# Norm, router, scatter and routed bias of the first layer put into one stage of a graph transformer kernel

### Which function is being tuned?

```python
def _L0_ffn_ref(x, router_w, router_b, expert_w, expert_b):
    E, K = (8, 2)
    scores = jnp.einsum('bsh,eh->bse', x, router_w) + router_b
    probs = jax.nn.softmax(scores, axis=-1)
    top_probs, expert_ids = jax.lax.top_k(probs, K)
    y = jnp.einsum('bsh,edh->bsed', x, expert_w) + expert_b
    out_k = jnp.take_along_axis(y, expert_ids[..., None], axis=2)
    w = top_probs / (jnp.sum(top_probs, axis=-1, keepdims=True) + 1e-09)
    out = jnp.einsum('bsk,bskh->bsh', w, out_k)
    return out
```

### Which lines change?

The calls of norm_stage, router_stage and scatter_stage of the first layer are replaced by one call of a new function, routed_front_stage. It is one block, so the two stage boundaries between the three are gone.

All loads (router_w, router_b, expert_b) are asked for at its start. The norm is as before, but DVE signals each scaling with the semaphore scaled. PE takes the scores of a tile when the column chunk in which that tile ends is scaled. Scores go to bank 6, counts to bank 7.

The turns of k.nT move: seven of the ten tiles are turned behind the scores, while the choice goes on, and three behind the turning of comb. They use three banks (3 to 5) in place of eight. ACT copies three tiles, then waits for the choice and takes the exponentials, copies four more, lays out combT, and copies the last three.

In DVE's stream the one-hot rows and their sum come before the weights, and comb is made behind the weights. PE's order is counts first, then comb. DVE does not wait for the counts until comb's sum is written. The chain from the counts to k.slot is as before.

comb is no longer stored to memory and loaded again: the bias matmuls read combT. The bias is computed behind the last turns, in banks 0 to 5. POOL waits for k.slot by a semaphore, and then issues the 20 indirect stores as before.

The diff, cut to its core (what is left out are the buffers, the means, variances, squares and roots, which are those of norm_stage, and parts of the choice that are those of router_stage, in the same order):

```diff
+def routed_front_stage(k, E, NG, rw_dram, rb_dram, eb_dram, rows_dram):
...
+    SCORES, COUNTS, TURN, COMB = 6, 7, 3, 0
+    RT = 3
+    FIRST, HALFWAY = 3, 7
...
+        with nc.Block() as block:
+            @block.sync
+            def _(sp):
+                sp.dma_start(rw[:], rw_dram).then_inc(w_in, 16)
+                sp.dma_start(rb[:], rb_dram.partition_broadcast(NT)).then_inc(w_in, 16)
+                sp.dma_start(eb[:], eb_dram).then_inc(w_in, 16)
...
+                def scores(t):
+                    pe.wait_ge(scaled, FC * ((NT * (t + 1) - 1) // CW + 1))
+                    for f in range(FC):
+                        mm = nc.tensor.matmul(ps[0:NT, SCORES, E * t:E * t + E], k.nT[:, f, tile_cols(t)], rw[:, f, :],
+                                              start=(f == 0), stop=(f == FC - 1))
+                    return mm
+
+                def turn(t):
+                    for h in range(2):
+                        n = 2 * t + h
+                        if n >= RT:
+                            pe.wait_ge(copied, n - RT + 1)
+                        for f in range(3):
+                            mm = nc.tensor.transpose(ps[0:NT, TURN + n % RT, P * f:P * f + P], k.nT[:, 3 * h + f, tile_cols(t)],
+                                                     k.ident[:])
+                        mm.then_inc(turned, 1)
+
+                means(0)
+                means(1)
+                variances(0)
+                means(2)
+                variances(1)
+                variances(2)
+                pe.wait_ge(w_in, 48)
+                for t in range(TILES):
+                    mm = scores(t)
+                mm.then_inc(done, 1)
+                for t in range(HALFWAY):
+                    turn(t)
+                pe.wait_ge(cum, 1)
+                pe.wait_ge(consts, 4)
+                both = hot[:, 2].rearrange("p t e -> p (t e)")
+                nc.tensor.matmul(ps[0:NT, COUNTS, 0:TILES * E], before[:], both, start=True, stop=True)
+                nc.tensor.matmul(ps[0:NT, COUNTS, TILES * E:2 * TILES * E], k.ones[0:NT, 0:NT], both,
+                                 start=True, stop=True).then_inc(counted, 1)
+                pe.wait_ge(comb_done, 1)
+                for t in range(TILES):
+                    mm = nc.tensor.transpose(ps[0:E, COMB + t // 4, NT * (t % 4):NT * (t % 4) + NT], comb[:, 0, t, :],
+                                             k.ident[0:NT, 0:NT])
+                mm.then_inc(comb_turned, 1)
+                for t in range(HALFWAY, TILES):
+                    turn(t)
+                pe.wait_ge(laid, 2)
+                pe.wait_ge(copied, 2 * TILES)
+                for o in range(FC):
+                    if o >= 2:
+                        pe.wait_ge(out, o - 1)
+                    for c in range(CH):
+                        mm = nc.tensor.matmul(ps[:, 3 * (o % 2) + c, 0:CW], eb[:, P * o:P * o + P], combT[:, cols(c)],
+                                              start=True, stop=True)
+                    mm.then_inc(bias_done, 1)
...
+                def copy(t):
+                    for n in (2 * t, 2 * t + 1):
+                        act.wait_ge(turned, n + 1)
+                        nc.scalar.activation(node[:, t, HALF * (n % 2):HALF * (n % 2) + HALF], ps[0:NT, TURN + n % RT, 0:HALF],
+                                             ACT.Copy).then_inc(copied, 1)
+
+                squares(0)
+                squares(1)
+                roots(0)
+                squares(2)
+                roots(1)
+                roots(2)
+                for t in range(FIRST):
+                    copy(t)
+                act.wait_ge(neg, 1)
+                nc.scalar.activation(ex_sb[:], ex_sb[:], ACT.Exp)
+                nc.scalar.activation(tmp[:, 1, :], tmp[:, 0, :], ACT.Exp).then_inc(ex, 1)
+                for t in range(FIRST, HALFWAY):
+                    copy(t)
+                act.wait_ge(comb_turned, 1)
+                nc.scalar.activation(combT[:, 0:1000].rearrange("p (b n) -> p b n", b=2), ps[0:E, COMB:COMB + 2, 0:500],
+                                     ACT.Copy).then_inc(laid, 1)
+                nc.scalar.activation(combT[:, 1000:T], ps[0:E, COMB + 2, 0:250], ACT.Copy).then_inc(laid, 1)
+                for t in range(HALFWAY, TILES):
+                    copy(t)
...
+                pool.wait_ge(slots, 1)
+                for t in range(TILES):
+                    pool.wait_ge(copied, 2 * t + 2)
+                    for j in range(2):
+                        pool.indirect_dma_start(rows_dram, bass.IndirectOffsetOnAxis(ap=k.slot[:, j, t:t + 1], axis=0),
+                                                node[:, t, :], None).then_inc(sent, 16)
+                pool.wait_ge(sent, 16 * 2 * TILES)
...
+                def scale(c):
+                    dve.wait_ge(root, c + 1)
+                    nc.vector.reciprocal(r[:, c, :], r[:, c, :]).then_inc(rec, 1)
+                    dve.wait_ge(rec, c + 1)
+                    for f in range(FC):
+                        nc.vector.tensor_tensor(k.nT[:, f, cols(c)], k.nT[:, f, cols(c)], r[:, c, :], ALU.mult).then_inc(scaled, 1)
...
+                scale(2)
+                ch.step(nc.vector.memset(combT[:, T:TP], 0.0))
+                ch.step(nc.vector.memset(carry[:, 0, :], 0.0))
+                ch.step(nc.vector.memset(start[:, 0:1], 0.0))
+                dve.wait_ge(done, 1)
+                dve.wait_ge(w_in, 48)
+                ch.then(nc.vector.tensor_tensor(sc[:], ps[0:NT, SCORES, 0:TILES * E].rearrange("p (t e) -> p t e", t=TILES),
+                                                rb[:].unsqueeze(1).broadcast_to([NT, TILES, E]), ALU.add))
+                for t in range(TILES):
...
+                nc.vector.tensor_tensor(tmp[:, 0, :], top[:, :, 1], top[:, :, 0], ALU.subtract).then_inc(neg, 1)
+                ch.then(nc.vector.tensor_copy(idf[:], idx[:]))
+                for t in range(TILES):
+                    for j in range(2):
+                        ch.step(nc.vector.tensor_scalar(hot[:, j, t, :], k.index16[0:NT, 0:E], idf[:, t, j:j + 1], None, ALU.is_equal))
+                ch.wait()
+                nc.vector.tensor_tensor(hot[:, 2], hot[:, 0], hot[:, 1], ALU.add).then_inc(cum, 1)
+                dve.wait_ge(ex, 1)
+                ch.then(nc.vector.tensor_reduce(tmp[:, 2, :], ex_sb[:], AX_X, ALU.add))
+                ch.then(nc.vector.reciprocal(tmp[:, 3, :], tmp[:, 2, :]))
...
+                ch.step(nc.vector.tensor_copy(k.weight[:], pr[:]))
+                for t in range(TILES):
+                    for j in range(2):
+                        ch.step(nc.vector.tensor_scalar(comb[:, j, t, :], k.index16[0:NT, 0:E], idf[:, t, j:j + 1],
+                                                        pr[:, t, j:j + 1], ALU.is_equal, ALU.mult))
+                ch.wait()
+                nc.vector.tensor_tensor(comb[:, 0, :, :], comb[:, 0, :, :], comb[:, 1, :, :], ALU.add).then_inc(comb_done, 1)
+                dve.wait_ge(counted, 1)
+                for t in range(TILES):
+                    ch.then(nc.vector.tensor_tensor(carry[:, t + 1, :], carry[:, t, :], ps[0:NT, COUNTS, E * (TILES + t):E * (TILES + t) + E], ALU.add))
+                ch.step(nc.vector.tensor_tensor(over[:], carry[:, TILES, :].unsqueeze(2).broadcast_to([NT, E, TILES]),
+                                                thr[:].unsqueeze(1).broadcast_to([NT, E, TILES]), ALU.is_gt))
+                ch.then(nc.vector.tensor_tensor(pos[:], ps[0:NT, COUNTS, 0:TILES * E].rearrange("p (t e) -> p t e", e=E),
...
+                nc.vector.tensor_copy(k.slot[:], row[:]).then_inc(slots, 1)
+                for o in range(FC):
+                    dve.wait_ge(bias_done, o + 1)
+                    g = 3 * (o % 2)
+                    xo = k.xT[:, o, :].rearrange("p (c n) -> p c n", c=CH)
+                    nc.vector.tensor_tensor(xo, xo, ps[:, g:g + CH, 0:CW], ALU.add).then_inc(out, 1)
         k.counts_dram = nc.dram_tensor("counts_keep", (NT, CH, TILES, CW), I16, kind="Internal").ap()
-        comb0 = nc.dram_tensor("comb0", (8, TP), F32, kind="Internal").ap()
         hw_dram = nc.dram_tensor("h1_projected", (4, NT, TILES, 512), F32, kind="Internal").ap()
...
             mix_project_stage(k, a["L0_out"], a["L0_bias"], a["xT"])
-        norm_stage(k, "ln1")
-        router_stage(k, "r0", 8, a["L0_router_w"], a["L0_router_b"], True, comb0, NG0)
-        scatter_stage(k, "s0", rows, a["L0_expert_b"], comb0)
+        routed_front_stage(k, 8, NG0, a["L0_router_w"], a["L0_router_b"], a["L0_expert_b"], rows)
         block_stage(k, "e0", NG0, 8, a["L0_experts"], rows)
         combine_stage(k, "c0", rows)
```

123 lines of the change are left out of this document (added).

### What does the profiler show before the change?

The page is one execution under the profiler, slowest core; times in us unless marked ns, Lnnn a source line. Parts: engine busy times, 40 slices in busy tenths (PEclk is TensorE's granted clock), DMA queues, the critical chain, the costliest instruction groups (busy, mean ns, idle before and its releaser), DMA issues. The chain is left out here.

```text
span 3141.3 us, 32212 instructions
## 1 busy us (share of the span) xinstructions
PE 2653.1 (84%) x11643; PEld 2027.9 (65%) x11643; DVE 1639.6 (52%) x2470; ACT 881.9 (28%) x1208; POOL 258.6 (8%) x251
## 2 busy tenths in 40 slices
PE   4996988989569957999899969999796895993994
PEld 3995554588459937956587745555695454863883
DVE  4348885632538754133327258887313735314995
ACT  3100012021137713201222234442212301213882
POOL 0000000000030030000000023332000400002003
PEclk9999998999669968978899989999897896996996
DMA  5300004320079932100113251200523000108996
GB/s 154 142 21 9 8 20 139 111 110 1 2 258 420 378 104 86 32 14 14 70 62 110 74 133 55 66 33 30 149 66 80 1 0 4 58 14 296 418 418 222
DMA packets 118537, 344.00 MB, mean 110 GB/s; under 512 B 43556, under 2 KB 55741, under 8 KB 109621
## 3 DMA queue, kind: packets, MB, share of 16 engines
q1 hardware_dynamic: 82100, 266.75, 23.9%
q10 hardware_dynamic: 18400, 44.85, 3.8%
q0 software_dynamic: 17920, 30.81, 3.7%
HBM read 257.82 MB, written 84.47 MB: 109 GB/s over the span
## 5 line engine op out<-in xcount | busy, mean ns | idle before, releaser
L2288 PE MATMUL ps<-g_p,g_h 125*128 125x418 f32 x960 | 341.3, 516 | 25.5 <-DVE g_p L2386 25.5
L2288 PEld LDWEIGHTS ps<-g_p,g_h 125*128 125x128 f32 x960 | 182.6, 190 | 182.0 <-issue 182.0
L1205 PE MATMUL ps<-e_wh,e_xh 128*128 128x384 f32 (+1 forms) x456 | 168.3, 369 | 0.4 <-DVE e_wl L1363 0.4
L1205 PE MATMUL ps<-e_wh,e_xl 128*128 128x384 f32 (+1 forms) x456 | 163.6, 359 | 0.0
L1205 PE MATMUL ps<-e_wl,e_xh 128*128 128x384 f32 (+1 forms) x456 | 163.5, 359 | 0.0
L1567 DVE TENSOR_TENSOR e_wl<-e_w,e_wh 128x1536 fp32r<-128x1536 f32 x84 | 145.1, 1753 | 11.9 <-ACT e_wh L1516 11.7
L2525 PE MATMUL ps<-g_p,normed 125*128 125x418 f32 x360 | 130.2, 523 | 17.4 <-DVE g_p L2638 17.4
L1363 DVE TENSOR_TENSOR e_wl<-e_w,e_wh 128x2304 fp32r<-128x2304 f32 x48 | 122.6, 2559 | 35.5 <-ACT e_wh L1327 35.4
L2379 DVE SCALAR_TENSOR_TENSOR ps<-g_rows,g_logits,normed 125x418 f32<-125x418 f32 x120 | 127.5, 1071 | 22.3 <-ACT normed L2309 10.5
L1205 PE MATMUL ps<-w_hi,h_hi 128*125 128x384 f32 (+1 forms) x320 | 110.3, 345 | 25.9 <-DVE w_lo L2797 15.7
L558 PE MATMUL ps<-hot_src,hot_dst 125*125 125x418 f16 x588 | 125.6, 368 | 3.7 <-DVE hot_dst L502 3.6
(11 more groups left out here) (453 smaller groups left out, 5841.7 us busy)
## 6 DMA issues: line engine op xcount, KB each, us to landing
e_w<-in_L_experts SPq DMA_DIRECT2D x84, 768.0 KB, 10.3
e_w<-in_L_experts SPq DMA_DIRECT2D x48, 1152.0 KB, 9.9
e_x<-expert_rows SPq DMA_DIRECT2D x52, 384.0 KB, 11.1
expert_rows<-e_y ACTq DMA_DIRECT2D x52, 384.0 KB, 7.0
expert_rows<-la_zeros ACTq DMA_DIRECT2D x9, 1536.0 KB, 14.1
wa_w<-in_L_W SPq DMA_DIRECT2D x16, 768.0 KB, 4.5
h<-normed SPq DMA_DIRECT2D x48, 209.0 KB, 1.9
h_tile<-h SPq DMA_DIRECT2D x10, 1000.0 KB, 5.5
```

Source lines behind the costliest of these rows:

```text
L1205: mm = nc.tensor.matmul(out, lhs[a], rhs[b], start=(start and m == 0), stop=(stop and m == 2))
L2288: mm = nc.tensor.matmul(ps[:, f, 0:CW], h_sb[:, i % 2, t, P * f:P * f + P], pr[:, n % 2, t, :], start=(t == 0), stop=(t == TILES - 1))
```

### What were the times without the change?

| | |
|---|---|
| runs | 3147.97, 3137.21, 3149.17 us; median 3147.97 |
| profiled execution, its own time | 3143.14 us |
| its span, first to last instruction | 3141.3 us |
| PE busy | 84% of the span |
| DVE busy | 52% |
| ACT busy | 28% |
| POOL busy | 8% |
| mean granted TensorE clock | 0.90 of full speed |

### Did it help?

Faster: a run takes 0.58% less time than it did.

| | before | after |
|---|---|---|
| median | 3145.33 us (8 runs, 3137.21 to 3149.17) | 3127.26 us (8 runs, 3121.06 to 3133.94) |
| profiled execution, its own time | 3143.14 us | 3127.17 us |
| its span | 3141.3 us | 3125.3 us |

The ratio is 0.9942, 95% interval 0.9927 to 0.9956: 18.1 us faster by the medians, where 21 were forecast, and 3127.3 in place of 3123, inside the range. A later comparison of the same two programs is in line: 0.9944 (0.9927 to 0.9960), medians 3126.97 (6 runs) and 3146.83 (11 runs).

The account below looks back on a forecast made before the run. No engine is full: the chain of scores, choice, slots, 20 indirect stores and their landing bounds the stretch. Gains of 15.6 + 3.0 + 2.5 = 21.1 us give 3123 us, likeliest case 3116 to 3130, with A and B 3110 to 3135.

Parts of the forecast that it names:

- Norm kept, scores from 797.5, half clock after 801.3: PE's scores start after chunk 0's scaling, mostly at half clock, and end at 822.1 against 837.70: 15.6 us gained.
- Rival A: PE's clock holds through the scores: they gain 22.2 us in place of 15.6, total 27.7, 3117 us; chance 0.14.
- Choice, 3.0: DVE's chain from scores to slots loses its waits for PE and Exp: 23.2 us becomes 20.2, 3.0 gained.
- rival B: Node turns through PE and ACT hold the counts; slots come 6.6 us later, gain 14.5, 3130 us; chance 0.11.
- Slot to first store, 2.5: With tile 0 already copied, POOL waits for slots alone: 2.9 us becomes 0.4, 2.5 gained.
- Rival C: Scores start only when the last chunk is scaled: gain 7.6 us, 3137 us; chance 0.05.
- Rival D: POOL's store issues stretch beside other engines' work; at a doubled pitch of 3.0, 8.8 us slower, 3153 us; chance 0.04.
- The sum: Scores, choice and slot to first store: 15.6 + 3.0 + 2.5 = 21.1 us, with everything behind unchanged.
- The level, 3123 for 3127.3: The forecast time of the whole kernel, 3123 us, taken from four times with a mean of 3144.4.

Follow-up runs that it names:

- old_order: Changed kernel with DVE's one-hot rows back beside comb and PE turning comb before the counts; 3133.28 us, ratio 0.9957 to the kernel before.
- late_turns: Changed kernel with all 20 half tiles of nodes turned only after the slots are written; 3125.73 us, ratio 0.9929 to the kernel before.
- turns_behind_comb: late_turns without its wait for the slots, so all node turns follow comb's turns in one row; 3127.12 us, ratio 0.9927 to the kernel before.
- late_scores: Changed kernel with every tile's scores waiting until all 18 scalings are done; 3142.32 us, ratio 0.9982 to the kernel before.
- after_again: Changed kernel profiled once more, unaltered; 46.84 us from first store to e_x's load.
- before_second: Kernel before, unaltered, for a second profile; 3150.41 us, ratio 1.0003, and 49.58 us from first store to e_x's load.
- before_third: Kernel before, unaltered, for a third profile; 3149.16 us, ratio 1.0003, and 46.91 us from first store to e_x's load.
- dense_between: Changed kernel plus an unread 418-column matmul behind each of the first nine score tiles; 3135.80 us, ratio 0.9969 to the kernel before.
- both_new: Changed kernel with router weights loaded and chunks moving, tiles 0 to 5 turned between chunks' scores, slots before comb; 3119.60 us, ratio 0.9915 to the kernel before.
- score_rows: Changed kernel with router weights loaded and nodes moving, ACT copying scores and PE turning them back by tiles; 3124.72 us, ratio 0.9932 to the kernel before.

### Why was the prediction right?

- **Norm kept, scores from 797.5, half clock after 801.3.** Right: 797.80 (the norm itself began 0.27 later), and the clock fell at 801.2. That was inside chunk 0, which took 4.60 us and not 4.0; the wait for chunk 1 hid it. Scores seen at 50.97 from the norm's start, where 822.2 less 771.35, 50.9, was forecast. The term was 15.6, measured 15.4. Rival A (the clock holds, 27.7 us) did not come. The sentence of the Trainium skill, "TensorE: Matmul & The Clock Gate", section "What's actually happening", that activity releases the throttle, would have led to A; in the changed kernel 17.75 busy us out of 17.80 went by at 0.50.
- **Choice, 3.0.** Measured 3.2 (23.23 to 20.04). The counts were over by 831.8, some 4 us ahead of DVE, where I gave 3: DVE's work, not the half tiles, set the pace, and rival B did not come. Its threshold was worked out wrong: with the counts 1.2 us behind the turns, they reach 835.5 when a half tile takes (835.5 - 1.2 - 822.1) / 14 = 0.87 us, not 1.1. Measured were 0.64 (14 halves from 822.40 to 831.38), so the margin was smaller than stated, and it held. old_order shows the term and also its second part, Exp's wait, which the sum had at 0.3 and which would be 2.1 in this stage.
- **Slot to first store, 2.5.** Measured 2.5 (2.87 to 0.35). late_turns gives 2.96 for its undoing, turns_behind_comb shows that the turning during the choice isn't needed for it.
- **Rival C** (scores only after the last scaling) is late_scores, and its 7.6 us of gain would have been the result: measured 7.7 at the first store (92.48 to 84.79). By the runs it was 0.9982, which is 5.7 us, with an interval of 1.3 to 10.1. **Rival D** did not come: POOL's pitch is 1.50 us as before.
- **The sum.** 21.1 us forecast; at the first store it is 21.1 (92.48 to 71.36). That it agrees to a tenth is luck in part: the first term came out 0.2 short and the second 0.2 over. The profiled span shrank by 16.0: 0.3 were lost before the norm, 2.4 in the landing of the scatter and 2.5 behind e_x's load, in code that is the same. The repeats account for the landing by its variation, as far as they reach. The rest behind e_x was 2231.9 us before and 2234.4 after; after_again has 2228.7, before_second 2235.3, before_third 2232.5, so it varies by more than the 2.5. That the medians give 18.1, 19.9 in the later pair, fits 21 within their intervals (0.9942 is 18.2 us, its interval 13.8 to 23.0); whether 1 to 3 us of the gain are lost behind the first store stays open.
- **The level, 3123 for 3127.3.** 21 us below a mean of four times with 3137.2 among them; the median of eight was 3145.3, 0.9 above the 3144.4 that I took; the other 3 us are the gain, 18.1 by the medians for 21.1.

### What carries over to other kernels?

Sum the marks on the chain, not the busy work: moving a wait from "all of it" to "this chunk" gave 13.4 of the 21 us, and nothing was computed less. Before crediting an early piece of work, ask how much of it must be early: here one tile of ten. And an engine's order inside the critical chain is worth the same look as its waits: comb in front of the slots cost 4 us that no wait showed.

### What did the runs show of the hardware that I had not expected?

- Under the 8-column scores the clock fell from 1.00 to 0.50 with PE busy, and matmuls of 418 columns among them (dense_between) neither prevented it nor brought it back in 27.7 us. 418-column scores with turns of 128 columns between them held it (both_new), with less busy time, and 418-column scores alone brought it back (score_rows, at about 807.3). The turns in the changed kernel brought it back too, at about 828.4, though PEld was busy beside them for 5.81 of 5.90 us, so a weight load for each short matmul isn't by itself what keeps it down. What decides isn't settled by these runs.
- The landing of the same 20 indirect stores, 7.7 MB, varied from 45.6 to 49.6 us from first store to e_x's load between executions, while the marks before it repeat within 0.1 us for the same kernel (three profiles of the one, two of the other). One profile a side can't tell 2 us in it.
- ACT's load of Exp's table stands directly in front of the first Exp in its order, and ran as soon as ACT was free, not when Exp's input was there: at 810.57 before, at 827.13 in the changed kernel. Merging stages moved 1.28 us from an idle stretch to within 1 us of the path.
